# Four graph networks on eight cores: the recurrent stage's order of work by graph, and the order at three layer norms

## The diff under test

On TensorE each cell is now done whole for one graph and then for the other: input products, recurrent products, squaring halves. ScalarE does all gates and the tanh of a graph before it turns to the other. VectorE's order in that stage stays. The 16 squaring halves of the stage move to other slots (slot 2n + k is graph k in cell n), most of them to the first cells of the windows. At the layer norms VectorE adds graph 1's second half ahead of splitting graph 0, and takes its first moments there in the first two of them and after graph 0's second split in the third. In the third of them, ahead of the attention, TensorE's transposes of graph 1 go into the middle of its own neighbour product, behind graph 0's products, and ScalarE's copies follow.

```diff
-LSTM_HALVES = [2, 2, 2, 0, 2, 2, 2, 0, 0, 0, 0, 0, 2, 0, 2, 0, 0, 0, 0, 0]
+LSTM_HALVES = [2, 2, 4, 0, 0, 0, 4, 0, 0, 0, 0, 0, 4, 0, 0, 0, 0, 0, 0, 0]
@@ ScalarE
                 def lstm():
                     for n in range(len(CELLS)):
-
-                        gates(0, n, range(2))
-                        if n:
-                            tanh_c(1, n - 1)
-                        gates(0, n, range(2, len(GATES[n])))
-                        gates(1, n, range(2))
-                        tanh_c(0, n)
-                        gates(1, n, range(2, len(GATES[n])))
-                    tanh_c(1, len(CELLS) - 1)
+                        for k in range(OWN):
+
+                            gates(k, n, range(len(GATES[n])))
+                            tanh_c(k, n)
@@ ScalarE, def heads
                     act_norm_half(act, LN_L3 + 2, 1, 0)
                     rows_T_kept(0)
+                    neighbours_kept(0)
                     act_norm_half(act, LN_L3 + 3, 1, 1)
-                    neighbours_kept(0)
+                    self_kept(0)
                     rows_T_kept(1)
-                    self_kept(0)
                     neighbours_kept(1)
                     self_kept(1)
@@ VectorE, def halves_normed
                     half_stats(dve, ln + 2, 1, 0)
+                    x_added(layer, 1, 1)
+                    if layer < 2:
+                        half_stats(dve, ln + 3, 1, 1)
                     half_split(layer, 0, 0)
                     half_moments(dve, ln + 2)
                     half_split(layer, 0, 1)
-                    x_added(layer, 1, 1)
-                    half_stats(dve, ln + 3, 1, 1)
+                    if layer == 2:
+                        half_stats(dve, ln + 3, 1, 1)
                     half_moments(dve, ln + 3)
@@ TensorE
-                def x_part(k, n, between=None):
+                def x_part(k, n):
...
-                            if between and 0 in gates:
-                                between()
@@
                 def lstm():
-                    pe.wait_ge(hf_ok, OWN)
                     for n in range(len(CELLS)):
-                        more = n + 1 < len(CELLS) and CELLS[n + 1][1] > 0
-                        if CELLS[n][1] == 0:
-                            for k in range(OWN):
-                                x_part(k, n)
-                                lstm_halves(2 * n + k)
-                            for k in range(OWN):
-                                if more:
-                                    x_part(k, n + 1)
-                        else:
-                            for k in range(OWN):
+                        for k in range(OWN):
+
+                            x_part(k, n)
+                            if CELLS[n][1]:
                                 h_part(k, n)
-                                if more:
-                                    x_part(k, n + 1, lambda: lstm_halves(2 * n + k))
-                                else:
-                                    lstm_halves(2 * n + k)
+                            lstm_halves(2 * n + k)
                     pe_norm(pe, NORMED[1])
@@ TensorE, def heads
                     neighbours(0, lambda: rows_transposed(0))
-                    rows_transposed(1)
                     self_product(0)
                     neighbour_product(0)
-                    neighbours(1)
+                    neighbours(1, lambda: rows_transposed(1))
                     self_product(1)
                     neighbour_product(1)
```

## The computation

```python
h = relu(layernorm(x)); x = x + L0(h, adj)     # two batch-normed products
h = relu(layernorm(x)); x = x + L1(h, adj)     # two graph products, then the LSTMs
h = relu(layernorm(x)); x = x + L2(h, adj)     # two graph convolutions
h = relu(layernorm(x)); x = x + L3(h, adj)     # a spectral step, masked attention, feed-forward
# L3 needs the largest eigenvalue of adj
# inside L1, after its two graph products:
def step(carry, x_t):
    h, c = carry
    g = x_t @ Wih.T + h @ Whh.T + bias
    i, f, gg, o = split(g, 4)
    c = sigmoid(f) * c + sigmoid(i) * tanh(gg)
    h = sigmoid(o) * tanh(c)
    return (h, c), None
for p in range(1, 5):                          # p steps over each window of p nodes
    last = lstm_last(Wih[p-1], Whh[p-1], bih[p-1], bhh[p-1], windows(h, p))
    h = h.at[last node of each window].set(last)
```

## The kernel as it stood

| | |
|---|---|
| median of 3 runs | 325.81 us (325.69 to 326.13) |
| profiled execution | 325.36 us |
| span of its slowest core | 323.6 us (321.4 to 323.6 over the cores) |
| mean granted TensorE clock of that core | 0.994 |
| TensorE matmul busy | 299.9 us (93%) |
| VectorE busy | 210.9 us (65%) |
| ScalarE busy | 199.0 us (62%) |
| GpSimd busy | 91.2 us (28%) |
| chain that ended last | PE 73%, ACT 14%, DVE 6%, DMA 3%, issue 2%, POOL 2% |

### One profiled run, no edit

One profiled execution on the slowest core, in us unless ns is written; L12 is line 12 of the kernel. 1 busy time (PEld: TensorE's weight loads), 2 busy tenths in 40 slices (PEclk: granted clock), 3 DMA queues, 4 the chain that ended last, 5 costly groups with the idle time before them and its releaser, 6 DMA issues.

```text
span 323.6 us, 5018 instructions; the slowest of 8 cores (321.4 to 323.6 us)
## 1 busy us (share of the span) xinstructions
PE 299.9 (93%) x1661; PEld 216.9 (67%) x1661; DVE 210.9 (65%) x756; ACT 199.0 (62%) x429; POOL 91.2 (28%) x149
## 2 busy tenths in 40 slices
PE   8899999999999999899989888989996999999992
PEld 8776666766664334777457687967685875777771
DVE  0789976895477866722143544587626788799866
ACT  1658776577278885644464454668416259999850
POOL 0558886663000000310000102012003140086462
PEclk9999999999999999999999999999999999999997
DMA  7699700000000000000000000000000018600001
GB/s 180 187 321 315 293 2 2 0 0 2 0 0 0 2 2 0 0 0 2 0 0 0 2 1 0 2 1 0 3 0 0 2 38 198 156 2 0 5 1 65
DMA packets 4393, 14.43 MB, mean 45 GB/s; under 512 B 656, under 2 KB 1168, under 8 KB 3984
## 3 DMA queue, kind: packets, MB, share of 16 engines
q1 hardware_dynamic: 4368, 14.12, 15.3%
HBM read 10.45 MB, written 0.52 MB: 34 GB/s over the span
## 4 chain that ended last, share of the span: by engine, by line
PE 73%; ACT 14%; DVE 6%; DMA 3%; issue 2%; POOL 2%; POOLq 0%; DVEq 0%; ACTq 0%
PE PS L1540 9%; PE PS L1525 9%; PE PS L1601 8%; PE PS L432 7%; PE PS L434 7%; PE PS L433 7%; PE PS L497 7%; ACT SM L827 4%; ACT PT L839 4%; PE PS L1614 4%; PE PS L448 3%; DMA front<-in_front 3%; PE PS L440 2%; ACT GA L723 2%; POOL AFFINE L378 1%
## 5 line engine op out<-in xcount | busy, mean ns | idle before, releaser
L378 POOL TENSOR_TENSOR AFFINE<-VE,MHALF 128x2 f32<-128x2 f32 (+3 forms) x36 | 32.3, 898 | 94.8 <-DVE NMEAN L370 48.1
L723 ACT ACTIVATE GA<-PS,GB 128x128 f32<-128x128 f32 (+3 forms) x72 | 27.4, 425 | 26.6 <-PE PS L1614 14.2
L432 PE MATMUL PS<-mats,hnL 128*128 128x512 f32 x88 | 40.8, 463 | 1.9 <-DVE hnL L1195 1.7
L497 PE MATMUL PS<-powers 128*128 128x512 f32 x112 | 33.4, 427 | 3.9 <-ACT powers L527 2.3
L434 PE MATMUL PS<-mats,hnH 128*128 128x512 f32 x88 | 34.6, 393 | 0.0
L433 PE MATMUL PS<-mats,hnH 128*128 128x512 f32 x88 | 34.4, 391 | 0.0
L404 ACT ACTIVATE hn<-XR,AFFINE 128x128 f32<-128x128 f32 x56 | 23.1, 484 | 14.9 <-POOL AFFINE L391 14.8
L1525 PE MATMUL PS<-aggS,W 128*128 128x512 f32 x64 | 30.0, 593 | 0.0
L1540 PE MATMUL PS<-hr,W 128*128 128x512 f32 x64 | 28.8, 605 | 0.0
L680 ACT ACTIVATE hr<-H,AFF 128x512 f32<-128x512 f32 x32 | 24.2, 806 | 4.8 <-PE PS L1540 4.3
L497 PEld LDWEIGHTS PS<-powers 128*128 128x128 f32 x112 | 19.8, 189 | 10.6 <-issue 3.9
(11 more groups left out here) (272 smaller groups left out, 635.8 us busy)
## 6 DMA issues: line engine op xcount, KB each, us to landing
XR<-in_x SPq DMA_DIRECT2D x7, 512.0 KB, 11.9
W<-in_blocks SPq DMA_DIRECT2D x1, 3008.0 KB, 25.3
powers<-qk SPq DMA_DIRECT2D x12, 128.0 KB, 2.5
mats<-qk SPq DMA_DIRECT2D x12, 128.0 KB, 2.5
front<-in_front SPq DMA_DIRECT2D x1, 1112.5 KB, 8.2
adjN<-in_adjN SPq DMA_DIRECT2D x1, 1024.0 KB, 11.9
ROW<-in_rows SPq DMA_DIRECT2D x1, 704.0 KB, 16.9
X<-in_x SPq DMA_DIRECT2D x1, 512.0 KB, 9.0
```

Source lines behind the costliest of these rows:

```text
L378: g.tensor_tensor(ln_of(RSTD, j), ln_of(VE, j), MHALF[:, 0:LN_TILES[j]], ALU.pow).then_inc(ln_rstd, 1)
L432: t.matmul(ps, low[:, m, :], matH[:, m, :], start=start and m == 0, stop=False)
L497: last = t.matmul(bank(EIG[n % 2]), eig_src(s)[:, m, r * P:(r + 1) * P], eig_src(s)[:, m, :], start=m == 0, stop=m == NT - 1 and s >= DOUB ...
L723: a.activation(GA[:, k, gate, 0:width], gate_bank(k, n, gate), ACT.Tanh if gate == 2 else ACT.Sigmoid, bias=GB[:, 4 * (p - 1) + gate:4 * ( ...
```

## On the chip

The edit saved 3.5% of the run time.

The changed kernel takes 314.38 us (median, 314.25 to 314.48) against 325.75 us for the kernel before, measured beside it: a ratio of 0.9652 with a 95% interval of 0.9638 to 0.9667, or 11.4 us less. The forecast was 317.7 us, with a range down to 314.5 us. Executions in which some cores show a lower granted TensorE clock than usual, and which take longer, are left out of the times here.

A forecast was written before the change was run, and what follows sets the result against it. The prediction took TensorE to pace the recurrent stage where it isn't waiting. It summed 5 us of gaps, 1.5 us of drains and refills and 1.5 us at the fourth layer norm to 8 us: 317.7 us, range 314.5 to 321.5 us.

The forecast's parts named there:

- The step that failed: Recurrent stage: 5 us of its 5.3 us of gaps go, and about 1.5 us of pipeline drains and refills at them.
- visible waits: TensorE's gaps in the recurrent stage: 2.1 us window's output, 1.6 us hidden state, 1.6 us squared block; 5 of 5.3 us go.
- drains and refills of the pipeline: TensorE at the gaps of the recurrent stage: about 1.5 us saved, an estimate.
- The premise behind it: Recurrent stage: TensorE sets the pace where it isn't waiting, being busy 9.00 of 9.00 us from 198 to 207 us.
- one graph's turn: Recurrent stage: one graph's full turn, some 2 us or more, covers the other's gates, cell state and tanh, in last steps too.
- the forecast's stretch: Steady stretch of the recurrent stage, 198 to 207 us: TensorE busy 9.00 us, ScalarE 4.04, VectorE 3.70.
- The rival for slower: Recurrent stage: ScalarE, waiting for the cell sum ahead of each tanh, becomes the pace; near 329 us; chance of slower 0.03.
- Its 329 us: Rival's time: an extra 0.3 us or so in each of 20 turns of the recurrent stage, with the gaps kept.
- The layer norms: Fourth layer norm: with graph 0's products moved ahead, the first update of x starts some 1.5 us earlier.
- the other two norms: The two other boundaries, at layer norms before the last changed one: put at zero.
- The squarings: Recurrent stage: two squarings together at a window's first step cover the next step; no size of their own.

## Review

### Why the prediction was wrong

The forecast of a clear gain was right, and the change works where it was said to; the time lies 3.3 us below the forecast and 0.12 us below its range.

**The main cause.** The two orders in the recurrent stage bring 10 of the 11.4 us, and ScalarE's is the larger part. With ScalarE's old order alone put back the kernel took 320.44 us against 314.38 us; with TensorE's old order alone 318.48 us; with the squarings in their old slots 314.54 us; with the old order at the layer norms 315.49 us. In ScalarE's old order the tanh of one graph waited for two gates of the other, and so for the other's recurrent products: hidden states and window outputs came late, and TensorE waited, in the steady stretch as at window changes. With its new order each graph's chain, from its recurrent products to its hidden state, ends while the other's products and then its own next input products run. TensorE's order puts input products where at last steps there were none. After both the stage is TensorE's: busy 48.00 of 48 us, and with recurrent products that wait for no hidden state the kernel takes the same time (314.33 and 314.44 us). Window outputs were not freed in that run; by the trace they are in time, the narrowest one, at the change to p = 4, at 187.65 us (187.26 + 0.39), with the weight loads that need it at 187.70 us, directly behind the loads ahead of them.

**The step that failed: the recurrent stage was sized at 6.5 us and gave 9 us by the traces, 10 us by the runs.** The forecast took 5 us from visible waits and 1.5 us, an estimate for which it read no row, for drains and refills of the pipeline. From the first input products to the last recurrent products, the stage went from 54.86 us (157.02 to 211.88) to 46.85 us (155.33 to 202.18), 8.0 us less. By window length, from its first input products to those of the next, for the last one to the last recurrent products (starts read from the timelines, us):

| | p = 1 | p = 2 | p = 3 | p = 4 | sum |
|---|---|---|---|---|---|
| before | 7.52 | 15.74 | 15.38 | 16.22 | 54.86 |
| ScalarE's old order put back | 7.49 | 14.47 | 14.95 | 15.48 | 52.39 |
| TensorE's old order put back | 7.12 | 12.45 | 14.92 | 14.95 | 49.44 |
| after | 7.09 | 11.62 | 13.76 | 14.38 | 46.85 |

(Before, one of the eight squared blocks stands in p = 2 that after stands in p = 3. The sums agree on all cores of a run to 0.05 us, but for one core of the kernel before with 55.40 us.) The visible waits were 5.3 us; the other 2.7 us are time in which TensorE counted as busy and did not advance, nearly twice the estimate.

The premise behind it held only in part. A stretch from 198 to 207 us in which TensorE was busy 9.00 of 9.00 us was read as TensorE setting the pace. Up to about 205 us it did: that part holds the first products of the last window length (p = 4) and a squared block, and a hidden state that was ready at 203.22 us (202.93 + 0.29) was read at 204.02 us. From there to the last step the loop through the late tanh set the pace of the kernel before, though TensorE counted as busy. Each set of recurrent products starts 0.05 to 0.06 us after the hidden state ends (205.63 + 0.29 and 207.62 + 0.29 us below, and 209.58 + 0.29 us with the products at 209.92 us):

```profile
205.63 0.29 DVE L1248 TENSOR_TENSOR HB<-GA,TC 128x128 f32<-128x128 f32 x1 [1.68 <-ACT TC L729]
...
205.98 0.97 PEld L1614 LDWEIGHTS PS<-HB,W 128*128 128x128 f32 x8
...
207.62 0.29 DVE L1248 TENSOR_TENSOR HB<-GA,TC 128x128 f32<-128x128 f32 x1 [0.38 <-ACT TC L729]
...
207.97 0.97 PEld L1614 LDWEIGHTS PS<-HB,W 128*128 128x128 f32 x8
```

The turns there, from one graph's recurrent products to the other's, are 1.95 to 1.99 us; with the same order on TensorE and ScalarE's new one they are 1.875 us. On TensorE's new order, ScalarE's old order gave a turn of 1.955 us, ScalarE's new order 1.79 us, and the old order with recurrent products that wait for no hidden state 1.785 us. Nor does one graph's turn, put at some 2 us or more, cover the other graph's chain alone: it is 1.79 us at p = 4, and the hidden state comes 0.28 us after it (199.67 against 199.39 us), under the graph's own input products.

Two terms were put at nothing: the start of the stage, where the old kernel waited 0.6 us for both graphs' inputs and the new one starts with the first graph's, and the end, from the last recurrent products to the next run of squarings, 3.98 us before (211.88 to 215.86) and 3.54 us after (202.18 to 205.72). With the last layer norm, below, the traces account for some 10.4 of the 11.4 us. The rest is not placed; ahead of any change, at the first update of x at the first of the three norms, the cores of the kernel before are already 2.2 us apart (128.13 to 130.35 us).

The Trainium skill, in "Perfetto Trace Analysis", section "Identifying the Most-Contended Engine", says that the busy share of matmuls is no good measure of how near TensorE is to its limit, since pipelined instructions look smaller in a trace, and has one read instead the share of weight loads, beside the share of the peak FLOPs. The traces agree on the products and on the loads in part. With ScalarE's old order put back, in nine steady microseconds, the products are busy for 8.98 us and the loads for 8.42 us, and in the changed kernel both for 9.00 us. But in the kernel before, from 206 to 209 us, in a turn of 1.99 us, the loads are busy for 2.94 of 3.00 us; and of the 0.47 us that they lack in the forecast's stretch (8.53 of 9.00 us), 0.45 us lie in its first six, with a window's first products and a squared block.

**The rival for slower.** That ScalarE, waiting for the cell sum ahead of each tanh, would become the pace did not happen: it does wait 0.42 us for the cell sum ahead of each tanh, but it is busy 6.71 of 9 us in the steady stretch, and the hidden state is there 0.6 us before it is read. The order that the rival feared brought the largest single part of the gain. Its 329 us also do not follow from its terms: 20 turns of 0.3 us on 325.8 us, less 1.5 us at the last layer norm, are 330.3 us.

**The layer norms.** The forecast was 1.5 us, all of it at the last of the three, and undoing the order at all three costs 1.1 us by the medians, 0.9 us by the ratios. By the traces the stretch there lost 1.8 us (12.27 to 10.43 us from the first update of x to the first x1), and the way from the first x1 to the first masked scores grew by 0.5 us (13.1 to 13.6 us), so some is given back. At the other two norms, put at nothing, old and new order differ by about 0.1 us by the traces. Mechanism and sign held; that the size came near is in part luck, since the stretch lost more than forecast and the giving back was not forecast.

**The squarings.** The forecast gave the new slots a share in covering the next step. The runs show none: with the old ones the median is 0.16 us higher, and the ratio to the kernel before the same to 0.0001. By the traces the stage is 0.3 us longer with them (47.16 against 46.85 us), and TensorE waits in neither.

What stays open: why the eight weight loads of the input products take 1.06 us instead of 0.97 us at p = 4 with TensorE's old order, and how the 2.7 us divide between stalls at window changes and in steady turns. Three turns at p = 4 before (1.96, 1.99 and 1.95 us against 1.79 us) make about 0.5 us of them. With ScalarE's old order put back alone, the stage is 5.5 us longer than after (52.39 against 46.85 us): 3.4 us are visible waits, for a window's output and for a squared block, and 2.1 us are not. Of these, 1.1 us go when the recurrent products no longer wait for the hidden state.

### What to carry to other kernels

Where two independent recurrences share engines, count one graph's whole chain, from its products to the hidden state, and see that it ends within the other's turn and the graph's own work that needs no hidden state (here its next input products); a tanh put "in a gap" between the other's gates can make the chain wait for the other's products. Before calling a stretch bound by TensorE, compare the time of one turn with the least that the same products take elsewhere, and see whether what they read was there before they started: busy products alone do not tell a full pipe from a stalled one. A wait of TensorE for something that VectorE writes may start two engines away: the late squared block was cured by ScalarE's order, not by moving the squarings.

### What the runs showed that was not expected

The busy time of the products hides stalls of up to about 0.2 us in each turn. In nine steady microseconds the profile shows TensorE busy for 8.98 us with 74 products, where ScalarE's old order is put back, and for 9.00 us with 83 of the same shape in the changed kernel, both at a granted clock of 1.00. The weight loads tell the two apart (8.42 and 9.00 us), but they do not always: in the kernel before, from 206 to 209 us, they are busy for 2.94 of 3.00 us in a turn of 1.99 us. The count and the time of a turn show it each time.
